# Adding the squares of three chunks on GpSimd before TensorE sums them, with row transfers split into 112 and 15 rows

### What does this kernel compute?

```python
attn = stable_softmax(sim, axis=-1)
attn = jnp.einsum('gh,bhnij->bgnij', w_th, attn)
out = jnp.einsum('bhnij,bhnjd->bhnid', attn, vw)
out = jnp.concatenate([out_bos, out], axis=1)
attn_out = (out @ w_out + b_out)[:, :n]

def _ternary_linear(x, w):
    alpha = jnp.mean(jnp.abs(w))
    w_t = jnp.sign(w) * (jnp.abs(w) > 0.5 * alpha).astype(w.dtype)
    rms = jnp.sqrt(jnp.sum(x * x, axis=-1, keepdims=True)) / jnp.sqrt(d)
    return jnp.einsum('bsd,fd->bsf', x / (rms + EPS), w_t)

x = _layernorm(x + attn_out)
h = jax.nn.gelu(_ternary_linear(x, w_up), approximate=False)
x = _layernorm(x + _ternary_linear(h, w_down))
```

### What does the change do?

For chunks 0 to 2, GpSimd adds the four square tiles into one, in two additions (`fold_squares`), and TensorE sums that one tile with 8 products instead of 32; the sum stands behind the step's `o_part` instead of ahead of it. Transfers of 127 rows become one of 112 and one of 15 rows, in the loads of x, in the residual rows, and in the stores; the last row's store moves from SyncE's queue behind the two on ScalarE's. The feed-forward weights load ahead of the first window of rows; the transfer of PT goes in two halves. Step 0's first query product uses the other bank and waits for one copy less. The products for v0 and bos take 32 columns of weights instead of 64. VectorE's work for chunk 3 (`hidden_sum`, `second_sum`, `second_norm`) and for chunk 5 (`residual`, `input_scale`, `up_input`) moves ahead within or between steps.

```diff
             "f_rstd2", "f_out"))
+        f_fold, f_folded = sem("f_fold"), sem("f_folded")
         f_ss, f_shift2, f_out7 = map(sem, ("f_square_sum", "f_shift2", "f_out_last"))
...
-            return 3 if n % 4 == 3 else 1
+            return 4 if n % 4 == 3 else 1
...
+
+        def y_bank(s, b):
+            return Y_BANK[b if s == 0 else 0]
...
                 sp.dma_start(xq[:, t0 + TPI:t0 + 7, :], x[b, 1 + ITER_TOK:897, :].rearrange("(m p) c -> p m c", p=P)).then_inc(s_xq[2 * b + 1], 16)
-                sp.dma_start(xq[0:127, t0 + 7, :], x[b, 897:1024, :]).then_inc(s_xq[2 * b + 1], 16)
+                sp.dma_start(xq[0:112, t0 + 7, :], x[b, 897:1009, :]).then_inc(s_xq[2 * b + 1], 16)
+                sp.dma_start(xq[112:127, t0 + 7, :], x[b, 1009:1024, :]).then_inc(s_xq[2 * b + 1], 16)
...
+            for i in range(2):
+                sp.dma_start(w_ff[:, i, :].rearrange("p (t d) -> p t d", t=FT) if i == 0 else w_ff[:, 1, :],
+                             w_up.rearrange("(t p) d -> p t d", p=P) if i == 0 else w_down).then_inc(s_wff, 16)
             sp.wait_ge(s_zero, 1)
...
             x_load(1)
-            for i in range(2):
-                sp.dma_start(w_ff[:, i, :].rearrange("p (t d) -> p t d", t=FT) if i == 0 else w_ff[:, 1, :],
-                             w_up.rearrange("(t p) d -> p t d", p=P) if i == 0 else w_down).then_inc(s_wff, 16)
             sp.dma_start(wth8[:, :], w_th.unsqueeze(1).broadcast_to([H, IL, H])).then_inc(s_small, 16)
             sp.dma_start(b_sb[:, :], b_out.rearrange("(c o) -> c o", o=1)).then_inc(s_small, 16)
-            sp.wait_ge(s_eva, read_no("A", "p", 2))
-            sp.wait_ge(s_evd, read_no("D", "p", 3))
-            sp.dma_start(pt_rows.rearrange("g o c -> o g c"), PT[:, :, :]).then_inc(s_pt, 16)
-            sp.wait_ge(s_pt, 16)
+            for half in range(2):
+                sp.wait_ge(s_eva, read_no("A", "p", 2 * half))
+                sp.wait_ge(s_evd, read_no("D", "p", 2 * half + 1))
+                hs = slice(8 * half, 8 * half + 8)
+                sp.dma_start(pt_rows[hs].rearrange("g o c -> o g c"), PT[:, hs, :]).then_inc(s_pt, 16)
+            sp.wait_ge(s_pt, 32)
             sp.dma_start(R[:, :, :], pt_rows.rearrange("g (a b) c -> (g a) b c", a=IL)).then_inc(s_R, 16)
...
                     sp.dma_start(xr[n == 7][:, 0, :], x[b, t0:t0 + P, :]).then_inc(s_xr[n == 7], 16)
-                    sp.dma_start(xr[n == 7][0:P - 1, 1, :], x[b, t0 + P:N, :]).then_inc(s_xr[n == 7], 16)
+                    sp.dma_start(xr[n == 7][0:112, 1, :], x[b, t0 + P:t0 + P + 112, :]).then_inc(s_xr[n == 7], 16)
+                    sp.dma_start(xr[n == 7][112:P - 1, 1, :], x[b, t0 + P + 112:N, :]).then_inc(s_xr[n == 7], 16)
                     sp.dma_start(xr[n == 7][P - 1:P, 1, :], x[b, 0:1, :]).then_inc(s_xr[n == 7], 16)
...
                     sp.dma_start(flat[t0:t0 + P, :], y2[own(n)][:, 0, :]).then_inc(f_store[own(n)], 16)
-                    sp.dma_start(flat[t0 + P:r0 + N, :], y2[own(n)][0:P - 1, 1, :]).then_inc(f_store[own(n)], 16)
+                    sp.dma_start(flat[t0 + P:t0 + P + 112, :], y2[own(n)][0:112, 1, :]).then_inc(f_store[own(n)], 16)
+                    sp.dma_start(flat[t0 + P + 112:r0 + N, :], y2[own(n)][112:P - 1, 1, :]).then_inc(f_store[own(n)], 16)
                     sp.dma_start(flat[r0:r0 + 1, :], y2[own(n)][P - 1:P, 1, :]).then_inc(f_store[own(n)], 16)
...
             sp.dma_start(flat[B * N - CHUNK + 1:B * N - P + 1, :], y2[own(n)][:, 0, :]).then_inc(f_store[own(n)], 16)
-            sp.wait_ge(f_out7, 2)
-            sp.dma_start(flat[B * N - N:B * N - N + 1, :], y2[own(n)][P - 1:P, 1, :]).then_inc(f_store[own(n)], 16)
             for n in range(CHUNKS - 4, CHUNKS):
...
+            def fold_squares(n):
+
+                pool.wait_ge(f_sum, 2 * n + 2)
+                tt(gT[0][:, 0:2, :], gT[0][:, 0:2, :], gT[0][:, 2:4, :], ALU.add).then_inc(f_fold, 1)
+                pool.wait_ge(f_fold, n + 1)
+                tt(gT[0][:, 0, :], gT[0][:, 0, :], gT[0][:, 1, :], ALU.add).then_inc(f_folded, 1)
+
...
                     if k == 5:
+                        if n < 3:
+                            fold_squares(n)
                         hidden_root(n)
...
                     copy(Y_out(b, part // 8 % 2, 2 * (part % 8)),
-                         bank[Y_BANK[0]][:, :].rearrange("p (h t i) -> p h t i", h=2, i=IL)).then_inc(s_Ye, 1)
+                         bank[y_bank(s, b)][:, :].rearrange("p (h t i) -> p h t i", h=2, i=IL)).then_inc(s_Ye, 1)
...
                 if s == LAG + 1:
-                    act.wait_ge(s_pt, 16)
+                    act.wait_ge(s_pt, 32)
                 if s == FIRST[0] - 1:
...
             flat = out.rearrange("b n c -> (b n) c")
-            act.dma_start(flat[B * N - P + 1:B * N, :], y2[own(7)][0:P - 1, 1, :]).then_inc(f_store[own(7)], 16)
+            t0 = B * N - P + 1
+            act.dma_start(flat[t0:t0 + 112, :], y2[own(7)][0:112, 1, :]).then_inc(f_store[own(7)], 16)
+            act.dma_start(flat[t0 + 112:B * N, :], y2[own(7)][112:P - 1, 1, :]).then_inc(f_store[own(7)], 16)
+            act.dma_start(flat[B * N - N:B * N - N + 1, :], y2[own(7)][P - 1:P, 1, :]).then_inc(f_store[own(7)], 16)
...
                 if s == LAG + 1:
-                    dve.wait_ge(s_pt, 16)
+                    dve.wait_ge(s_pt, 32)
                 if s > LAG:
...
                     at_lo(s - LAG)
+                for n, k in ffn(s):
+                    if k == 5 and n == 3:
+                        hidden_sum(n)
                 for n, k in ffn(s):
...
                 for n, k in ffn(s):
-                    if k == 5:
+                    if k == 5 and n < 3:
                         hidden_sum(n)
+                    if k == 5 and n == 3:
+                        second_sum(n)
+                    if k == 6 and n == 3:
+                        second_norm(n)
+                    if k == 0 and n == 5:
+                        residual(n)
+                if s == STEPS - 1:
+                    input_scale(5)
+                    up_input(5)
                 if s < 2:
...
                 for n, k in ffn(s):
-                    if k == 5:
+                    if k == 5 and n < 3:
                         second_sum(n)
...
                 for n, k in ffn(s):
-                    if k == 0:
+                    if k == 0 and n < 5:
                         residual(n)
-                    if k == 6:
+                    if k == 6 and n < 3:
                         second_norm(n)
...
             ct_lo(29)
-            input_scale(5)
             at_lo(31)
-            up_input(5)
             ct_lo(30)
...
                     if kind == "x":
-                        pe.wait_ge(s_xq[i], 48 if i % 2 else 16)
+                        pe.wait_ge(s_xq[i], 64 if i % 2 else 16)
                         for k in range(4):
...
                         for k in range(8):
-                            for lo in (0, 64):
+                            for lo in range(0, P, 32):
                                 c = P * k + lo
-                                ins = mm(bnk[lo:lo + 64, 2 * k:2 * k + 2], w_sb[2][:, c:c + 64], x0T[:, :],
+                                ins = mm(bnk[lo:lo + 32, 2 * k:2 * k + 2], w_sb[2][:, c:c + 32], x0T[:, :],
                                          start=True, stop=True)
...
                         for k in range(8):
-                            for lo in (0, 64):
-                                ins = mm(bnk[lo:lo + 64, 0:2], wo_sb[:, k, lo:lo + 64], v0T[:, 2 * k:2 * k + 2],
+                            for lo in range(0, P, 32):
+                                ins = mm(bnk[lo:lo + 32, 0:2], wo_sb[:, k, lo:lo + 32], v0T[:, 2 * k:2 * k + 2],
                                          start=(k == 0), stop=(k == 7), skip_group_check=True)
...
+                if n < 3:
+                    pe.wait_ge(f_folded, n + 1)
                 pe.wait_ge(f_sum, 2 * n + 2)
                 need(pe, f_hss, n)
+                tiles = 1 if n < 3 else FT
                 for i in range(CT):
-                    for t in range(FT):
+                    for t in range(tiles):
                         for lo in range(0, P, 32):
...
                                      squared(n)[:, t, P * i + lo:P * i + lo + 32], ones[:, 0:1],
-                                     start=(t == 0), stop=(t == FT - 1), skip_group_check=True)
+                                     start=(t == 0), stop=(t == tiles - 1), skip_group_check=True)
                 ins.then_inc(f_ss, 1)
...
                 if s < STEPS - 4:
-                    pe.wait_ge(s_Ye, 8 + 2 * s + b)
+                    pe.wait_ge(s_Ye, 8 + 2 * s + b - (s == 0))
                     c = (s // 4 + 1) % 6
-                    y_part(Y_BANK[0], slice(c * CHUNK, c * CHUNK + CHUNK), 4 * (s % 4) + 2 * b)
+                    y_part(y_bank(s, b), slice(c * CHUNK, c * CHUNK + CHUNK), 4 * (s % 4) + 2 * b)
...
                 for n, k in ffn(s):
```

(5 more changed lines are left out.)

### What did one profiled run look like?

One profiled execution on the slowest core, in us unless ns is written; L12 is line 12 of the kernel. 1 busy time (PEld: TensorE's weight loads), 2 busy tenths in 40 slices (PEclk: granted clock), 3 DMA queues, 4 the chain that ended last, 5 costly groups with the idle time before them and its releaser, 6 DMA issues.

```text
span 250.5 us, 9873 instructions
## 1 busy us (share of the span) xinstructions
PE 228.0 (91%) x4279; PEld 203.9 (81%) x4279; DVE 176.0 (70%) x461; ACT 162.9 (65%) x311; POOL 92.8 (37%) x111
## 2 busy tenths in 40 slices
PE   7798999999999999999999999999999878999930
PEld 6697989988899998889988788888888757889820
DVE  0643589988677883688467875678567988885870
ACT  2584466777666558974797559755977344988660
POOL 7044114531343351635435251525452622121550
PEclk9999799999999999999999999999999999999975
DMA  6637570020010002000201020010101001000011
GB/s 213 214 90 198 169 199 5 3 65 3 3 55 13 24 3 59 10 25 5 63 4 33 14 64 5 0 47 25 41 3 47 0 3 40 9 1 21 5 44 42
DMA packets 18911, 11.69 MB, mean 47 GB/s; under 512 B 2036, under 2 KB 17972, under 8 KB 18740
## 3 DMA queue, kind: packets, MB, share of 16 engines
q1 hardware_dynamic: 18016, 9.94, 14.0%
q10 hardware_dynamic: 852, 1.12, 1.3%
HBM read 8.91 MB, written 2.10 MB: 44 GB/s over the span
## 4 chain that ended last, share of the span: by engine, by line
PE 53%; DVE 19%; ACT 18%; issue 3%; DMA 2%; POOL 1%; POOLq 0%; SPq 0%; DVEq 0%; ACTq 0%
PE bank L1078 9%; PE bank L1080 8%; PE bank L1079 8%; PE bank L1227 6%; PE bank L1201 6%; DVE CTl L856 5%; ACT CTh L561 3%; PE bank L1185 3%; DVE AT L861 3%; ACT L653 3%; DVE E L870 2%; DMA xq<-in_L_attn_x 2%; ACT Yb L561 2%; ACT gT L653 2%; ACT E L705 2%
## 5 line engine op out<-in xcount | busy, mean ns | idle before, releaser
L856 DVE TENSOR_TENSOR CTl<-bank,CTh 128x512 fp32r<-128x512 f32 x64 | 41.0, 682 | 24.6 <-ACT CTh L561 24.4
L503 POOL TENSOR_TENSOR E<-E,rc 128x400 f32<-128x400 f32 x32 | 27.9, 871 | 81.6 <-DVE rc L878 81.5
L561 ACT ACTIVATE Yb<-bank 128x512 f32<-128x512 f32 x64 | 38.4, 600 | 28.4 <-PE bank L1080 28.0
L1078 PE MATMUL bank<-xTh,Gh 128*128 128x256 f32 x128 | 40.3, 315 | 3.0 <-ACT Yb L561 2.1
L705 ACT ACTIVATE E<-E 128x400 f32<-128x400 f32 x32 | 17.3, 540 | 37.2 <-DVE E L870 37.0
L1078 PE MATMUL bank<-CTh,Mh 128*128 128x256 f32 x128 | 37.0, 289 | 1.9 <-DVE CTl L856 1.9
L1079 PE MATMUL bank<-xTl,Gh 128*128 128x256 f32 x128 | 36.2, 282 | 0.0
L1080 PE MATMUL bank<-CTh,Ml 128*128 128x256 f32 x128 | 36.1, 282 | 0.0
L1080 PE MATMUL bank<-xTh,Gl 128*128 128x256 f32 x128 | 36.0, 281 | 0.0
L1079 PE MATMUL bank<-CTl,Mh 128*128 128x256 f32 x128 | 36.0, 281 | 0.0
L561 ACT ACTIVATE CTh<-bank 128x512 fp32r<-128x512 f32 x64 | 34.7, 599 | 1.9 <-PE bank L1227 1.8
(11 more groups left out here) (142 smaller groups left out, 465.7 us busy)
## 6 DMA issues: line engine op xcount, KB each, us to landing
raw<-in_L_attn_x SPq DMA_DIRECT2D x37, 64.0 KB
pt_rows<-PT SPq DMA_DIRECT2D x1, 1024.0 KB, 6.2
R<-pt_rows SPq DMA_DIRECT2D x1, 1024.0 KB, 6.9
xr<-in_L_attn_x SPq DMA_DIRECT2D x6, 128.0 KB
out<-y SPq DMA_DIRECT2D x6, 128.0 KB, 1.9
raw<-in_L_attn_x SPq DMA_DIRECT2D x12, 56.0 KB
w_sb<-in_L_attn_w_qkv ACTq DMA_DIRECT2D x2, 256.0 KB, 4.7
w_sb<-in_L_attn_w_qkv SPq DMA_DIRECT2D x2, 256.0 KB, 4.9
```

What stands on the lines that cost most here:

```text
L503: tt(e, e, rc[s % 2][:, :].unsqueeze(2).broadcast_to([P, TILES, WIN]), ALU.mult).then_inc(s_norm, 1)
L561: copy = lambda o, i, **k: nc.scalar.activation(o, i, ACT.Copy, **k)
L856: v.tensor_tensor(ct_view(CTl[s // 4 % 2], s % 4, q), c_view(s, q), ct_view(f32(CTh[s // 4 % 2][:, :, :]), s % 4, q), ALU.subtract).then_i ...
L1078: mm(o, wh, rh, start=start, stop=False, **k)
```

### What were the times without the change?

| what | value |
|---|---|
| time, median of 3 | 251.7 us |
| profiled execution: its own time / its span | 252.29 us / 250.5 us |
| mean granted TensorE clock | 0.974 |
| busy: PE, DVE, ACT, POOL | 228.0 (91%), 176.0 (70%), 162.9 (65%), 92.8 (37%) us |
| PE busy in 60 to 100 us from the start | 39.90 of 40.00 us |
| PE idle by what ended it, the largest | 2.4 us DVE AT, 2.1 us ACT Yb, 1.9 us DVE CTl |
| square_sum (L1297), one chunk | 64 PE records in 0.83 to 0.92 us |
| the 12 products of o_part behind it, first start to last start | 112.41 to 113.83 us |
| v0 (L1147) and bos (L1153), 64 columns of weights | 1.03 us each on the chain, 32 records |
| POOL subtraction of 128x512 (L517) | 1299 ns mean |
| store of 128 KB, issue to landing | 1.9 us median |

### Faster or slower?

Faster: a run takes 2.5% less time than it did.

The changed kernel takes 245.54 us, the median of 4 executions (244.78, 244.96, 246.12, 246.44), against 251.81 us for the kernel before beside it. The ratio is 0.975, with a 95% interval of 0.9708 to 0.9792: faster by 6.3 us. The profiled execution took 246.12 us, with a span of 244.2 us.

The account below looks back on a forecast made before the run. The prediction took TensorE to bound the kernel nearly everywhere, with only the stores counting behind the last result. Its terms, 0.4 + 2.2 + 0.7 + 0.4 + 0.7 + 0.2 = 4.6 us, gave 247.1 us, lowered to 246.9 us; range 245.2 to 248.8 us.

Parts of the forecast that it names:

- the squares: Chunks 0 to 2: TensorE's sum shrinks to a quarter, 1.9 us saved in all, of which some 0.4 us remains.
- the last stores: Kernel's end: rows of 112 spread over the DMA engines, the last store lands near 247.6 us, saving 2.2 us.
- the start: Step 0 and step 1's scores: bank wait gone 0.7 us, narrower v0 and bos 0.4 us, clock 0.7 us.
- VectorE's order: In the tail: VectorE's new order gives 0.2 us at most.
- a wait of 0.5 us: Chunks 0 to 2: additions last until 113.5 us, projection part until 113.0 us, so TensorE waits about 0.5 us.
- The way to a slower kernel that the forecast named: 15-row store slow; additions delay GpSimd's softmax division, TensorE loses over 1.5 us in three steps: about 252.5 us, chance 0.03.
- 0.7 us for the wait: At the start: TensorE's wait of 0.69 us for the bank goes, counted as 0.7 us.
- the narrower products: At the start: the narrower v0 and bos save about 0.2 us each, counted as 0.4 us.
- a clock that might stay up: Step 1's scores, 1.49 us against 0.85 us later: clock may stay up without the wait, worth 1.4 us, half counted.

### Why the forecast of the time held and several of its steps did not

The forecast was 246.9 us, out of 0.4 us from the squares, 2.2 us from the last stores, 1.8 us from the start and 0.2 us from VectorE's order. The measured 245.54 us lies in its range, 1.4 us below the forecast. The two spans (250.5 and 244.2 us) divide differently: -1.2 us from the additions and another -1.0 us from a drop of TensorE's clock, +3.0 us from the stores, +3.0 us from the start, +2.4 us from VectorE's order. The forecast was too high for the squares and too low for the other three, and these errors partly cancelled: that the sum came near is in part luck. The main causes of the 6.3 us are the split of the last 127 rows (3.0 us), the start (3.0 us, of which 1.46 us is a clock drop in the profiled execution of the kernel before, which not every execution has), and VectorE's order (2.4 us). The additions in the change's name cost 1.2 us. Of the two clock drops one fell into each of the profiled executions; without both the spans differ by 6.3 - 1.46 + 0.97 = 5.8 us.

**The last stores: right, a little too small.** The forecast read from the stretches after 247 us that one DMA engine alone moved 22 GB/s (share 0.07 of 16 engines), and that 112 rows would spread over the engines. With 112 and 15 rows the stretch is gone and the end comes 2.5 us after the issue instead of 5.5 us. With the 127 rows put back in one store, the last row's store still behind it, the kernel took 248.57 us, 5.8 us from issue to end: the split is the cause, and not the move of the last row. The Trainium skill, "DMA: Bandwidth & Descriptors", section "Why a DMA increments its semaphore by 16 and not by 1", says that the number of engines is the largest up to 16 that divides the slowest dimension of both sides, one for 127 partitions. By that rule 112 rows use 16 and 15 rows use 15. The trace agrees for the 127 rows, with a share of 0.07 and 22 GB/s for their long rest, and for the split in that the share is 0.76 and the rate 214 GB/s from 242 to 243 us, the 128-row store beside it included; it doesn't show the 15 rows apart. The forecast's term is 0.8 us too small, and not for the new stores: it let them land 2.6 us after the first issue, and the changed kernel's span ends 2.5 us after it. But it counted the old end only to about 249.7 us, where it took the transfer to stop, while the span ran to 250.5 us.

**The squares: wrong sign.** The forecast counted 1.9 us less work for TensorE in three steps (16, 20 and 24 of 0 to 31, one for each of the chunks 0 to 2), took off a wait of 0.5 us in each for GpSimd's additions, and kept 0.4 us. The wait came (0.59, 0.70, 0.90 us), but the step that failed is the one ahead of it: that TensorE's own work counts there. It was read from the stretch 60 to 100 us, where TensorE is busy 39.90 of 40 us, and used in these three steps, which have another limit: in step 20 of the kernel before TensorE already stood 0.41 us waiting for VectorE's x1n, the scaled tokens that it transposes next. With one tile summed and no additions at all, the lead over the kernel before stayed flat (2.93 us at step 15, 2.86 us at step 27), and TensorE waited 1.01 us for x1n in step 20; with all four tiles summed and no additions it stayed as flat (1.62 and 1.58 us). So nothing was to be won. (The lead is how much sooner VectorE starts a step's row maxima than in the kernel before; they stand right behind x1n in its order.) And the additions delay just that x1n. The timeline of the changed kernel in step 20:

```profile
135.20 1.30 POOL L529 TENSOR_TENSOR gT<-gT 128x512 f32<-128x512 f32 x1
136.26 0.68 DVE L880 TENSOR_TENSOR AT<-bank,AT 128x512 fp32r<-128x512 f32 x1
136.58 0.73 POOL L531 TENSOR_TENSOR gT<-gT 128x256 f32<-128x256 f32 x1
136.86 0.46 DVE L920 SCALAR_TENSOR_TENSOR roots<-roots 128x2 f32<-128x2 f32 x1
137.35 0.18 DVE L923 RECIPROCAL scales<-roots 128x4 f32<-128x4 f32 x1
...
137.57 0.60 DVE L930 TENSOR_SCALAR x1n<-res,mv,scales 128x128 f32<-128x128 f32 x2
```

The tiny operation on roots starts at 136.86 us beside the second addition and ends at 137.32 us, where the addition ends (137.31 us): 0.46 us instead of the 0.15 us it took in the kernel before. That is the 0.30 us which this step loses. In step 16 the first addition stretches the operation on roots by 0.28 us and the second the pair on x1n by 0.27 us, together about the 0.56 us lost there. When TensorE no longer waited for the additions, but they still ran, the three losses were the same, 0.58, 0.31 and 0.31 us. When they didn't run, there were none. The subtraction on AT, which has one input in PSUM, ran its usual 0.68 us beside an addition. Put into the kernel before with nothing else of the change, the additions and the shorter sum made it slower, by a ratio of 1.0043 (1.0012 to 1.0074), 1.1 us. The way to a slower kernel that the forecast named, a late softmax division on GpSimd, didn't come: GpSimd still idled 0.64 us for VectorE's rc ahead of the division in each of the three steps (0.65 us before). The Trainium skill, "SBUF — State Buffer", section "SBUF: two separate sides", calls the port pair that VectorE and GpSimd share an exclusive lock, held for the whole instruction by whichever starts first, and says that a VectorE operation with two SBUF inputs needs it against a GpSimd operation that reads SBUF, and so does one in a two-port mode. The trace agrees, with 0.43 to 0.47 us for the two-input operation on roots, each ending with the addition.

**A clock drop, not forecast in this place.** In step 20 of the profiled execution TensorE was busy 0.66, 0.31 and 0.77 us of three microseconds, and the granted clock was 0.50 from about 139.8 to 143 us; this cost 0.97 us of the lead. It came in the same place in the execution in which the additions ran without TensorE waiting for them, and neither in the two kernels without additions nor there in the other five with them (one of these, with VectorE's old order, lost 1.0 us in the same way at step 26). So TensorE's idle time in such a step doesn't bring it each time: with step 0 in one bank TensorE was busy 0.43 and 0.31 us of two microseconds in step 20, and the clock stayed at 1.00. What decides stays open. Of the four executions of the changed kernel two took 244.8 and 245.0 us at a mean clock of 0.988 and 0.989, two 246.1 and 246.4 us at 0.982. That this drop is what parts the pairs fits the numbers, but only one of the four has a trace.

**The start: right in kind, and partly luck of the execution.** The forecast had 0.7 us for the wait, 0.4 us for the narrower products, and half of 1.4 us for a clock that might stay up; the profiled pair shows 2.9 us from step 0 to step 2. With step 0 in one bank again 0.95 us of it went, with 64-column products 0.51 us. The rest, 1.47 us, is the size of the clock drop in the kernel before (1.46 us, see below). If the three parts add up, that leaves nothing for the loads that were moved or split, which no run put back alone. Here the forecast's reason isn't borne out: it said that the clock may stay up without the wait ahead of the scores. With step 0 in one bank the wait of 0.69 us was back, and the clock stayed up. And the kernel before with only the additions put in kept the wait (0.69 us) and the wide products, had a clock of 1.00 at the start, and went from step 0 to step 2 in just 1.46 us less. So the wait with the wide products is not enough to bring the drop; it came in one execution and not in another, and how often it comes with either start was not counted. The new start may have no part in these 1.46 us.

**VectorE's order: 0.2 us forecast, 2.4 us measured.** The forecast looked for a gain in the tail alone and took TensorE as the limit ahead of it, though around steps 28 to 31 TensorE waited for CTl and AT, the low parts that VectorE subtracts for its products. The waits of the kernel before:

```profile
PE bank L1227 <- DVE AT L861: 2.4, 3, 1.1
PE bank L1078 <- DVE CTl L856: 1.9, 1, 1.9
```

In the change these fell to 0.8 and 1.0 us, and from step 27 to step 31 the lead grew by 2.44 us. With VectorE's old order back alone it gained nothing there (0.49 us at step 27 and 0.42 us at step 31), and the kernel took 248.06 us. In the old order most of the moved operations stood behind the row sums, right ahead of the next step's CTl and AT; now they stand between the maxima and the row sums, where VectorE waits for the exponentials (its idle time there fell from 15.4 to 14.1 us).

### What carries over to other kernels?

Read the limit in the very step that a change touches: TensorE was busy for 91% of the kernel before, and yet VectorE was the limit in the steps where TensorE's work was cut. An idle GpSimd is not free: before giving it a two-input operation, look which VectorE operations on SBUF operands will start beside it and who waits for those. And compare the two traces step by step, since a total that comes out as forecast can hide a term of the wrong sign.

### What did the runs show of the hardware?

A VectorE operation on 128x2 elements with two SBUF inputs took 0.43, 0.46 and 0.47 us beside a GpSimd addition and 0.15 us otherwise, and ended within 0.02 us of the addition's end. A pair of VectorE operations with one SBUF tensor input took 0.87 us beside the second addition in step 16, and 0.60 us in step 20, where it started behind it. The subtractions with a PSUM input beside additions kept their 1.29 us for the pair and 0.68 us for the one.

A store of 127 rows of 512 bytes ran at 22 GB/s at its end; 112 and 15 rows, with the 128 rows beside them, reached 214 GB/s. The same start, with the same wait of 0.69 us, ran at a granted clock of 0.50 for about 3 us in one execution (the kernel before) and at 1.00 throughout in another (the kernel before with the additions alone), a difference of 1.46 us.
